# Cross-attention with a spectral feed-forward: the query computed with its features on partitions, scores from block-diagonal keys

## The diff under test

The query product swaps its operands: tiles of Wq are loaded as weights and the rows of n1 are streamed, so the result has its features on partitions and is split directly into the buffer that the scores read. The transpose of q goes. The weights' output features are put in another order on the host, and the bias is added per partition. The keys are no longer spread by DMA over a stack with zeros and copied out for every four tiles: the projected keys stay in float32, and once per batch a gain that is zero for the partitions of the other head splits them into block-diagonal pairs; a second copy of them is made for tiles 4 to 7. The score product has three passes over pairs of heads, each with 128 columns and 64 partitions.

```diff
-        key_stack = sb("key_stack", [P, 2, PAIRS, B * KEYS], F16)
-        batch_keys = sb("batch_keys", [P, 2, 2, PAIRS, KEYS], F16)
+        key_cols = sb("key_cols", [P, C, B * KEYS], F32)
+        batch_keys = sb("batch_keys", [P, 2, 2, C, HPC // 2, KEYS], F16)
...
-        q_parts = sb("q_parts", [P, 2, PAIRS, 2, 2, HD], F16)
-        qT = sb("qT", [P, 2, PAIRS, P], F16)
+        qT = sb("qT", [P, 2, 2, C, P], F16)
...
-            def stack_keys():
-
-                sp.wait_ge(filled, 3)
-                sp.wait_ge(kv_lo, 1)
-                for h in range(HPC):
-                    first = 2 * HD * (h % 2)
-                    sp.dma_start(key_stack[first:first + HD, :, h // 2::2],
-                                 kv_parts[HD * h:HD * h + HD]).then_inc(keys_spread, 16)
-                    sp.dma_start(key_stack[first + HD:first + 2 * HD, 0, h // 2::2],
-                                 kv_parts[HD * h:HD * h + HD, HIGH]).then_inc(keys_spread, 16)
-
-            def turn_q(b, t):
-
-                due(sp, (q_lo, at(b, t) + 1),
-                    (s_made, at(b, t) - 1), alone=True)
-                sp.dma_start_transpose(qT[:, t % 2], q_parts[:, t % 2].rearrange("p g u a d -> p (g u a d)")).then_inc(q_turned[t % 2], 16)
...
             def q_rest(b, t):
                 due(pool, (q_hi, at(b, t) + 1), alone=True)
-                parts_of = q_parts[:, t % 2].rearrange("p g u a d -> p a (g u) d")
-                rest(parts_of[:, LOW], q_sum[:, t % 2].rearrange("p (h d) -> p h d", d=HD),
-                     parts_of[:, HIGH]).then_inc(q_lo, 1)
+                rest(qT[:, t % 2, LOW].rearrange("p c n -> p (c n)"), q_sum[:, t % 2],
+                     qT[:, t % 2, HIGH].rearrange("p c n -> p (c n)")).then_inc(q_lo, 1)
...
+            def keys_high(b, t):
+
+                if t == 0 and isinstance(b, int):
+                    act.wait_ge(k_gain, 1)
+                due(act, (s_made, at(b, t) - 4))
+                for u in range(HPC // 2):
+                    act.activation(batch_keys[:, 0, HIGH, :, u], key_batches[:, :, b + t // TPB], ACT.Identity,
+                                   bias=0.0, scale=key_gains[:, u:u + 1]).then_inc(keys_hi, 1)
+
+            def copy_keys(b, t):
+
+                due(act, (s_made, at(b, t) - 4))
+                due(act, (keys_lo, 2 * b + 2))
+                act.activation(batch_keys[:, 1], batch_keys[:, 0], ACT.Copy).then_inc(keys_copied, 1)
+
+            def place_keys(b, t):
+
+                if t % TPB == 0 and not (t == 0 and isinstance(b, int)):
+                    keys_high(b, t)
+                if t % TPB == 4:
+                    copy_keys(b, t)
...
             def q_high(b, t):
 
                 due(act, (q_kept, at(b, t) + 1))
-                due(act, (q_turned[t % 2], rounds(b, t) * 16))
-                high(q_parts[:, t % 2, :, :, HIGH].rearrange("p g u d -> p (g u) d"),
-                     q_sum[:, t % 2].rearrange("p (h d) -> p h d", d=HD)).then_inc(q_hi, 1)
-
...
+                due(act, (s_made, at(b, t) - 1))
+                high(qT[:, t % 2, HIGH].rearrange("p c n -> p (c n)"), q_sum[:, t % 2]).then_inc(q_hi, 1)
...
-                dve.scalar_tensor_tensor(out=q_sum[:, t % 2], in0=ps_q[:], scalar=factors[:, QUERY:QUERY + 1], in1=bq_rows[:],
+                dve.scalar_tensor_tensor(out=q_sum[:, t % 2].rearrange("p (c n) -> p c n", n=P),
+                                         in0=ps_q[:].rearrange("p (c n) -> p c n", n=P), scalar=factors[:, QUERY:QUERY + 1],
+                                         in1=bq_cols[:].unsqueeze(2).to_broadcast([P, C, P]),
                                          op0=ALU.mult, op1=ALU.add).then_inc(q_kept, 1)
...
+            def keys_rest(b, t):
+
+                for u in range(HPC // 2):
+                    due(dve, (keys_hi, 2 * (b + t // TPB) + u + 1))
+                    dve.scalar_tensor_tensor(out=batch_keys[:, 0, LOW, :, u], in0=key_batches[:, :, b + t // TPB],
+                                             scalar=key_gains[:, u:u + 1], in1=batch_keys[:, 0, HIGH, :, u],
+                                             op0=ALU.mult, op1=ALU.subtract).then_inc(keys_lo, 1)
...
             def scores(b, t):
 
-                due(pe, (q_turned[t % 2], rounds(b, t) * 16 + 16))
+                due(pe, (q_lo, at(b, t) + 1))
                 due(pe, (s_shifted, at(b, t)))
...
-                for g in range(PAIRS):
-                    for kind in range(2):
+                for c in range(C):
+                    for i, (left, right) in enumerate(PASSES):
                         for half in range(2):
-                            of_head = slice(2 * HD * half, 2 * HD * half + 2 * HD)
-                            last = pe.matmul(ps_s[:, half, KEYS * g:KEYS * g + KEYS], qT[of_head, t % 2, g],
-                                             batch_keys[of_head, t // 4 % 2, kind, g],
-                                             start=(kind == 0), stop=(kind == 1))
+                            of_pair = slice(2 * HD * half, 2 * HD * half + 2 * HD)
+                            last = pe.matmul(ps_s[:, half, P * c:P * c + P].rearrange("p (u n) -> p u n", n=KEYS),
+                                             qT[of_pair, t % 2, left, c], batch_keys[of_pair, t // 4 % 2, right, c],
+                                             start=(i == 0), stop=(i == 2))
                 last.then_inc(s_made, 1)
...
-                for c in range(C):
-                    for i, (left, right) in enumerate(PASSES):
-                        last = pe.matmul(ps_q[:], n1T[:, t % 2, left, c], WqT[:, right, c],
-                                         start=(c == 0 and i == 0), stop=(c == C - 1 and i == 2))
+                for j in range(C):
+                    for c in range(C):
+                        for i, (left, right) in enumerate(PASSES):
+                            last = pe.matmul(ps_q[:, P * j:P * j + P], WqT[:, left, c, P * j:P * j + P], n1T[:, t % 2, right, c],
+                                             start=(c == 0 and i == 0), stop=(c == C - 1 and i == 2))
                 last.then_inc(q_made, 1)
```

More of the change, by code:

```diff
@@ L106, in xattn_ffn_kernel @@
         ffn = sb("ffn", [P, 2, C, D], F16)
-        bq_rows = sb("bq_rows", [P, D], F32)
         bo_rows = sb("bo_rows", [P, D], F32)
@@ L110, in xattn_ffn_kernel @@
         ident = sb("ident", [P, P], F32)
+        bq_cols = sb("bq_cols", [P, C], F32)
         bk_cols = sb("bk_cols", [P, C], F32)
+        head_mask = sb("head_mask", [P, HPC // 2], F32)
+        key_gains = sb("key_gains", [P, HPC // 2], F32)
         peaks = sb("peaks", [P, 3, 8], F32)
@@ L199, in xattn_ffn_kernel @@
         query_ready = sem("query_ready")
-        kv_hi, kv_lo, keys_spread, values_spread = map(sem, ("kv_hi", "kv_lo", "keys_spread", "values_spread"))
-        filled, ones_set, ffn_hi, ffn_lo = map(sem, ("filled", "ones_set", "ffn_hi", "ffn_lo"))
+        v_hi, v_lo, keys_hi, keys_lo, keys_copied, values_spread = map(
+            sem, ("v_hi", "v_lo", "keys_hi", "keys_lo", "keys_copied", "values_spread"))
+        filled, ones_set, mask_set, ffn_hi, ffn_lo = map(sem, ("filled", "ones_set", "mask_set", "ffn_hi", "ffn_lo"))
         x_stats, x_moments, x_var_eps, x_rstd, x_shift, n1_made, n1_hi, n1_lo = map(
@@ L205, in xattn_ffn_kernel @@
         q_made, q_kept, q_hi, q_lo = map(sem, ("q_made", "q_kept", "q_hi", "q_lo"))
-        keys_placed = sem("keys_placed")
         s_made, s_max, s_shifted, p_made, p_hi, p_lo = map(
@@ L215, in xattn_ffn_kernel @@
         x_in, y_out = ([sem(f"{name}_{group}") for group in range(GROUPS)] for name in ("x_in", "y_out"))
-        n1_turned, q_turned, p_turned, o_turned, n2_turned = (
+        n1_turned, p_turned, o_turned, n2_turned = (
             [sem(f"{name}_{turn}") for turn in range(2)]
-            for name in ("n1_turned", "q_turned", "p_turned", "o_turned", "n2_turned"))
+            for name in ("n1_turned", "p_turned", "o_turned", "n2_turned"))
         def due(eng, *waits, alone=False):
@@ L295, in _ @@
             sp.dma_start(wq_raw.rearrange("p (c n) -> p c n", c=C), Wq.rearrange(weight_rows, p=P)).then_inc(wq_in, 16)
-            sp.dma_start(bq_rows[:], bq.partition_broadcast(P)).then_inc(bq_in, 16)
+            sp.dma_start(bq_cols[:], bq).then_inc(bq_in, 16)
             sp.dma_start(bk_cols[:], bk).then_inc(cols_in, 16)
@@ L387, in turn_p @@
                                        prob_parts[:, t % 2].rearrange("p a f -> p (a f)")).then_inc(p_turned[t % 2], 16)
-            step = staged((-8, load), (8, store), (4, turn_o), (-4, turn_n1), (-1, turn_q), (6, turn_n2),
+            step = staged((-8, load), (8, store), (4, turn_o), (-4, turn_n1), (6, turn_n2),
                           (1, turn_p))
@@ L400, in _ @@
             step(0, -2)
-            stack_keys()
             step(0, -1)
@@ L436, in _ @@
             pool.memset(value_blocks[:].rearrange("p a b g w -> p (a b g w)").bitcast(F32), 0.0).then_inc(filled, 1)
```

(65 more changed lines are left out.)

## What the kernel has to compute

```
n1 = layernorm(x)
q, k, v = n1 @ Wq.T + bq, ctx @ Wk.T + bk, ctx @ Wv.T + bv
probs = softmax(q k^T / sqrt(32)) for each head, over the 64 keys
x = x + (probs v) @ Wo.T + bo
x = x + real(ifft(fft(layernorm(x)) @ w)) + bias
```

## Where the time went without the edit

| what | value |
|---|---|
| median of 3 runs | 723.38 us (723.01 to 724.85) |
| the profiled execution | 725.81 us, span 724.0 us |
| granted TensorE clock, mean | 0.981 |
| TensorE (PE), matmuls | 650.6 us busy, 90% |
| VectorE (DVE) | 620.6 us busy, 86% |
| GpSimd (POOL) | 590.9 us busy, 82% |
| ScalarE (ACT) | 423.0 us busy, 58% |
| main DMA queue | 96.3% of 16 engines' span |
| low half of the probabilities, DVE, 128x1024 (L972) | 1440 ns each |
| low half of q, POOL, 128x512 (L445) | 1310 ns each |

### One profiled run, no edit

One profiled execution on the slowest core, in us unless ns is written; L12 is line 12 of the kernel. 1 busy time (PEld: TensorE's weight loads), 2 busy tenths in 40 slices (PEclk: granted clock), 3 DMA queues, 4 the chain that ended last, 5 costly groups with the idle time before them and its releaser, 6 DMA issues.

```text
span 724.0 us, 18241 instructions
## 1 busy us (share of the span) xinstructions
PE 650.6 (90%) x6108; PEld 340.4 (47%) x6108; DVE 620.6 (86%) x911; ACT 423.0 (58%) x562; POOL 590.9 (82%) x664
## 2 busy tenths in 40 slices
PE   2884878798999999999999999999999999999886
PEld 2662664353444444444454444444444444454442
DVE  4676889998788999998999888989898999988962
ACT  3534765656456666665566766566666656655521
POOL 3777875988787889899898999899989998985563
PEclk9998889999999999999999999999999999999999
DMA  8683577999999999999999999999999999999983
GB/s 322 228 201 81 96 145 147 176 202 206 195 207 218 222 221 218 217 212 219 219 224 214 221 219 221 201 219 218 222 215 219 216 207 223 187 207 186 189 170 97
DMA packets 418598, 145.26 MB, mean 201 GB/s; under 512 B 405122, under 2 KB 406786, under 8 KB 418308
## 3 DMA queue, kind: packets, MB, share of 16 engines
q1 hardware_dynamic: 418564, 144.83, 96.3%
HBM read 25.77 MB, written 16.78 MB: 59 GB/s over the span
## 4 chain that ended last, share of the span: by engine, by line
SPq 23%; DVE 19%; PE 18%; DMA 14%; issue 14%; POOL 7%; ACT 3%; DVEq 1%; POOLq 0%; ACTq 0%
DMA rows<-in_x_dram 9%; PE ps_ffn L1231 5%; PE ps_proj L1220 5%; PE ps_q L1195 5%; SPq L386 5%; DMA n2T<-n_parts 5%; DVE o_parts L798 4%; SPq L372 4%; SPq L340 4%; SPq L379 4%; DVE most L936 3%; SPq L346 3%; POOL n_parts L445 2%; DVE rows L921 2%; DVE rows L984 2%
## 5 line engine op out<-in xcount | busy, mean ns | idle before, releaser
L1231 PE MATMUL ps_ffn<-ffn,n2T 128*128 128x512 f16 x768 | 178.1, 382 | 28.3 <-DMA n2T<-n_parts 25.4
L445 POOL TENSOR_TENSOR n_parts<-n,n_parts 128x512 f16<-128x512 f32 x128 | 155.7, 1233 | 41.2 <-ACT n_parts L584 41.2
L1220 PE MATMUL ps_proj<-WoT,oT 128*128 128x512 f16 x768 | 176.3, 379 | 5.4 <-DMA oT<-o_parts 4.3
L1195 PE MATMUL ps_q<-WqT,n1T 128*128 128x512 f16 x768 | 177.8, 381 | 2.7 <-DVE WqT L834 2.2
L693 ACT ACTIVATE prob<-shifted,factors 128x1024 f32<-128x1024 f32 x64 | 73.5, 1149 | 181.4 <-DVE shifted L942 181.4
L1231 PEld LDWEIGHTS ps_ffn<-ffn,n2T 128*128 128x128 f16 x768 | 71.2, 98 | 133.1 <-DMA n2T<-n_parts 38.5
L524 POOL TENSOR_TENSOR rows<-rows,bias_rows 128x512 f32 (+1 forms) x64 | 113.8, 1778 | 0.0
L1195 PEld LDWEIGHTS ps_q<-WqT,n1T 128*128 128x128 f16 x768 | 70.2, 98 | 83.4 <-issue 2.7
L1220 PEld LDWEIGHTS ps_proj<-WoT,oT 128*128 128x128 f16 x768 | 70.6, 98 | 82.2 <-DMA oT<-o_parts 6.3
L972 DVE SCALAR_TENSOR_TENSOR prob_parts<-prob,prob_parts 128x1024 f16<-128x1024 f32 x64 | 92.1, 1440 | 6.4 <-ACT prob_parts L699 6.3
L536 POOL TENSOR_TENSOR rows<-rows,bo_rows 128x512 f32 (+1 forms) x64 | 85.5, 1336 | 0.3
(11 more groups left out here) (121 smaller groups left out, 783.8 us busy)
## 6 DMA issues: line engine op xcount, KB each, us to landing
rows<-in_x_dram SPq DMA_DIRECT2D x32, 512.0 KB, 4.3
out_dram<-rows SPq DMA_DIRECT2D x31, 512.0 KB, 3.4
ctx_raw<-in_ctx_dram SPq DMA_DIRECT2D x1, 1024.0 KB, 5.3
weight_raw<-in_Wk_dram SPq DMA_DIRECT2D x1, 1024.0 KB, 7.7
ffn<-in_Wq_dram SPq DMA_DIRECT2D x1, 1024.0 KB, 9.9
ahead<-in_w_halves_dram SPq DMA_DIRECT2D x1, 1024.0 KB, 13.5
mirror<-in_w_halves_dram SPq DMA_DIRECT2D x1, 1024.0 KB, 15.6
weight_raw<-in_Wv_dram SPq DMA_DIRECT2D x1, 1024.0 KB, 11.4
```

Of the source, the lines that this page charges most:

```text
L445: return pool.tensor_tensor(to, whole, high, ALU.subtract)
L1195: last = pe.matmul(ps_q[:], n1T[:, t % 2, left, c], WqT[:, right, c], start=(c == 0 and i == 0), stop=(c == C - 1 and i == 2))
L1220: last = pe.matmul(ps_proj[:], oT[:, t % 2, left, c], WoT[:, right, c], start=(c == 0 and i == 0), stop=(c == C - 1 and i == 2))
L1231: last = pe.matmul(ps_ffn[:], n2T[:, t % 2, left, c], ffn[:, right, c], start=(c == 0 and i == 0), stop=(c == C - 1 and i == 2))
```

## A guess before measuring

TensorE was taken to bound the kernel: -0.25 us of waiting and +0.23 us of work per tile, about -1 us over 64 tiles, with about -4 us in setup, gave 717 us, range 707 to 732.

## On the chip

The kernel now needs 2.8% more time.

| | before | after |
|---|---|---|
| median | 723.19 us (720.12 to 724.85, 4 runs) | 743.58 us (741.55 to 744.26, 4 runs) |
| ratio | | 1.0283, 95% interval 1.026 to 1.0307 |
| span of the profiled execution | 724.0 us | 742.5 us |

A forecast was written before the change was run, and what follows sets the result against it.

The forecast's parts named there:

- the 36 more matmuls per tile: Query product on TensorE, 48 matmuls of 128 columns instead of 12 of 512: about 3.5 ns extra each, 0.12 us per tile.
- weight loads that are not hidden: Query product on TensorE: loads not hidden under 128 columns, 64 ns per pair, +0.47 us per tile, kernel near 736 us.
- Most of the 0.33 us of waiting per tile should go, say 0.25.: TensorE's wait for the transposed n2: removing the query transpose was to save about 0.25 of 0.33 us per tile.
- the tight second loop: SyncE's five transposes and load, back to back: 9.57 us per tile, losing about 1.3 us per two-tile turn.
- The per-batch key splits add under 0.1 us per tile.: Splitting the keys once per batch on VectorE: claimed to add under 0.1 us per tile.
- Together +0.23 us per tile: TensorE's added work per tile: 0.12 us for queries in 48 matmuls plus 0.11 us for scores in 12 steps.
- Setup ... about -4 us.: Setup before the loop: dropping eight scattering key copies, a split over 2048 columns and the first placing saves about 4 us.

## Afterwards

### Why the prediction was wrong

The forecast was 717 us, with 58% for faster. The kernel became slower, 743.58 us. The forecast counted the 36 more matmuls per tile at their time on TensorE, 0.12 us, and took weight loads that are not hidden for the strongest danger. That the code itself grows was put at nothing, and this is the step that failed by most. (That danger was also added up short: 0.47 + 0.11 - 0.25 us per tile over 64 tiles, less 4 us, gives 740 us and not 736.)

**The main cause, which no step of the forecast had: TensorE's loop body outgrew what stays loaded, and is fetched again in every turn.** Cutting the queries from 12 matmuls into 48 raises a body of eight tiles from 1,472 to 1,920 matmuls and weight loads. Before, no instruction packet moved in the steady turns; after, nine or ten of 16 KB move in each, and where the loop jumps back (at 461.16 us) TensorE loses 2.5 us before the scores, 0.9 in the queries and 1.4 in the values with no semaphore to wait for. Put back to 12 wide matmuls (with the old operands, the result used as if it were turned) and all else of the change kept, the kernel took 727.15 us, 16.4 less, with no packets in the steady turns and no stalls. The stalls at the five edges sum to 22 us; less came back, as waits for the transposed n2 stood behind them. The kernel before with 16 tiles written into the body of TensorE's loop, the same matmuls in the same order, took 741.1 us against 722.24. And with the 48 matmuls kept but passes of scores and values left out so that the body had 1,408 such instructions, it took 723.96 us, against 745.46 with 1,664. The Trainium skill, in "Runtime: NRT & Kernel Launch", section "Instruction fetch mechanics", says that instructions are fetched in blocks of 16 KiB, 256 instructions each, and that a taken branch to a target outside a window of two blocks forces a fetch ahead of execution, a stall. The packets of 16 KB and the stalls at the jump agree. The window of two blocks does not: the kernel before jumps back over 1,472 matmuls and loads without a packet or a stall, and here the measurement decides. It also calls the crossing of a block mostly hidden. Away from the edge the trace agrees, with one stage of values 0.7 us longer per turn; the edges took 3.6 to 5.2 us.

**"Most of the 0.33 us of waiting per tile should go, say 0.25."** This is the wait for the transposed n2. The premise was that SyncE's round of transposes and load, 19.14 us for two tiles back to back, was the tight second loop. That was read rightly: SyncE waited only 12.5 us from 300 to 600 us. The step from there to TensorE's wait is what failed. Without the transposes of q and nothing else changed, the kernel took 715.59 us, 6.6 less, and TensorE still waited 9.7 us for n2T from 300 to 600 us where it had waited 10.4. SyncE itself had got free, with 50.8 us of waiting in that stretch, and a limit of about 9.57 us per tile stayed. What sets it is open; the profile's chain points to the load of x, VectorE and GpSimd's split of n2. A chain that is busy end to end shows one limit, not the only one. In the kernel after, the wait did vanish from the loop (0.2 us from 140 to 620 us, before 18.3), but since TensorE had become slower: with its queries wide and the q transposes still gone, it was back, 8.3 us from 300 to 600 us alone.

**"The per-batch key splits add under 0.1 us per tile."** They were counted as VectorE's busy time and put on no path. As busy time two splits per batch come to 0.16 us per tile in the kernel after (651 ns each) and 0.28 with wide queries (1,106 ns each). And they do stand in the way: with wide queries the kernel took 727.15 us, and with the keys split once instead of per batch, on VectorE and ScalarE both, 715.23. That is 12 us, about twice what the removed transposes gave.

**"Together +0.23 us per tile" on TensorE.** It got 0.29: 0.09 in the queries, where 0.12 was forecast, and 0.20 in the scores, where 0.11 was. The feared unhidden loads did not come: 48 matmuls took 2.69 us, 56 ns each, not 64. This term was read well and cost little beside the others, for the three score passes stayed in the kernel that took 715.23 us.

**"Setup ... about -4 us."** The first scores came 4.3 us earlier, and at the eighth tile 0.07 us were left of it.

The sum by runs, starting from 722.24 us: without the q transposes 715.6; with three score passes and direct q but keys split once 715.2, nothing more; with the keys split per batch 727.2; with the queries in 48 matmuls 743.6. So the key splits took back more than the removed transposes gave, and the fetch added 16.4 us on top. (The second number comes with a kernel before of 725.15 us beside it instead of 722.24, so its step is uncertain by about 3 us.)

### What to carry to other kernels

Count the instructions of an unrolled loop body, loads too, before cutting a wide matmul into narrow ones: the columns stay the same, the body does not, and a body over the limit pays in every turn. Here it lay between 1,472 and 1,664 matmuls and loads. Look at the instruction queue in the profile for packets in the steady turns, and at waits named "issue" where the loop jumps. A wait on the busiest engine is worth removing only down to the next limit, so the quickest test is to leave the suspected work out and see how much of the wait remains.

### What the runs showed that was not expected

- The limit is sharp in its effect: 1,344, 1,408 and 1,472 matmuls and loads in the body gave no packet in the steady turns; 1,664, 1,920 and 2,048 gave 9, 10 and 11 packets per turn. So it is not just the part over the limit that is fetched: 1,664 is at most 192 over it and takes 9 packets, and 256 more add one. The body of 2,944 gave 13 or 14 packets per turn.
- The price of a turn's fetch differs: 3.6 to 5.2 us per edge in the kernel after, but 9.7 us at one edge (474.72 to 490.27 us less the usual 2.70 + 0.57 + 2.60 us) in the kernel before with its projection cut into 48 matmuls, 2.5 of them by a granted clock of 0.50 instead of 1.00.
- The main DMA queue gets slower too. From 222 to 540 us a packet of it took 28 to 30 ns of a DMA engine in the four kernels whose loop is fetched, and 25 to 27 ns in the five others (share of 16 engines x 318 us / packets). With only TensorE's loop written for 16 tiles instead of 8 it rose from 25.0 to 28.0 ns, though the instruction packets took only 0.6%. That kernel lost 14.0 us in the profiled execution, and only 6.0 of them at its two edges; TensorE's waits for turned tiles, 27.0 us instead of 18.3 from 140 to 620 us, are more than half of the rest. By what way the fetch slows the queue is not shown.
- Score steps on half the rows, two at a time, took 64 ns per pair at 128 columns (0.77 us for 12) and 36 ns at 64 columns (0.57 us for 16), while full steps of 128 columns took 56 ns.
